# Layer norms' inverse deviation as one power on GpSimd, in a fused two-layer block

**Profile.** One profiled execution on the slowest core, in us unless ns is written; L12 is line 12 of the kernel. 1 busy time (PEld: TensorE's weight loads), 2 busy tenths in 40 slices (PEclk: granted clock), 3 DMA queues, 4 the chain that ended last, 5 costly groups with the idle time before them and its releaser, 6 DMA issues.

```text
span 107.6 us, 2204 instructions; the slowest of 8 cores (105.6 to 107.6 us)
## 1 busy us (share of the span) xinstructions
PE 90.6 (84%) x826; PEld 66.0 (61%) x826; DVE 59.4 (55%) x194; ACT 39.9 (37%) x108; POOL 13.9 (13%) x40
## 2 busy tenths in 40 slices
PE   6999796599999999907978695699797879999991
PEld 2444642399999999603523181398363337999990
DVE  0605387475333223692565768435755663877672
ACT  4746441281222224212103121258961336744220
POOL 4005843000000000094000000013600000000000
PEclk9999999999998889997699999999999999999999
DMA  1999999999999974999910000000000000000000
GB/s 50 228 245 317 294 311 353 320 381 311 314 207 296 310 200 150 326 329 384 375 79 6 0 0 0 0 0 0 0 6 6 0 3 0 6 0 0 0 0 24
DMA packets 3809, 15.69 MB, mean 146 GB/s; under 512 B 572, under 2 KB 1364, under 8 KB 3160
## 3 DMA queue, kind: packets, MB, share of 16 engines
q1 hardware_dynamic: 3800, 15.56, 45.8%
HBM read 15.50 MB, written 0.07 MB: 145 GB/s over the span
## 4 chain that ended last, share of the span: by engine, by line
PE 52%; DVE 25%; issue 7%; ACT 5%; DMA 4%; POOL 2%; SPq 1%; POOLq 1%; DVEq 0%
PE low L252 25%; PE high L252 21%; DMA zT<-in_zT 4%; DVE rw_ L836 3%; DVE xc L831 2%; DVE y L837 2%; DVE st L814 2%; PE high L265 2%; PE high L260 2%; POOL km L795 2%; PE low L260 2%; DVE mv L815 1%; DVE nv L817 1%; ACT L626 1%; ACT yT L583 1%
## 5 line engine op out<-in xcount | busy, mean ns | idle before, releaser
L252 PE MATMUL low<-yT,w 128*128 128x128 f32 x192 | 26.5, 285 | 0.2 <-ACT yT L583 0.2
L252 PEld LDWEIGHTS low<-yT,w 128*128 128x128 f32 x192 | 24.3, 200 | 0.7 <-ACT yT L583 0.5
L260 PE MATMUL high<-zero 128*128 128x512 bf16 x73 | 21.7, 426 | 0.9 <-POOL zero L725 0.9
L252 PE MATMUL high<-w,h 128*128 128x128 f32 x128 | 18.4, 282 | 0.0
L252 PEld LDWEIGHTS high<-w,h 128*128 128x128 f32 x128 | 16.4, 196 | 0.5 <-DVE h L919 0.2
L260 PEld LDWEIGHTS high<-zero 128*128 128x128 bf16 x73 | 7.7, 111 | 8.7 <-issue 3.5
L919 DVE TENSOR_TENSOR h<-s,low 128x512 f32<-128x512 f32 x8 | 5.5, 688 | 10.4 <-PE low L252 10.0
L631 ACT ACTIVATE s<-low 128x512 f32<-128x512 f32 x8 | 4.7, 597 | 14.3 <-PE low L252 14.3
L707 ACT ACTIVATE h<-low,att 128x128 f32<-128x128 f32 x21 | 7.1, 367 | 7.0 <-PE low L252 7.0
L260 PE MATMUL low<-zero 128*128 128x512 bf16 x30 | 8.3, 381 | 1.4 <-DVE x L982 1.2
L265 PE MATMUL high<-ident,y 128*128 128x128 f32 x7 | 2.3, 325 | 7.3 <-DVE y L837 7.3
(11 more groups left out here) (209 smaller groups left out, 119.0 us busy)
## 6 DMA issues: line engine op xcount, KB each, us to landing
w<-in_w SPq DMA_DIRECT2D x8, 768.0 KB, 17.1
w<-in_w SPq DMA_DIRECT2D x4, 1024.0 KB, 17.5
att<-in_att SPq DMA_DIRECT2D x1, 1689.5 KB, 30.2
dec<-in_dec SPq DMA_DIRECT2D x1, 653.5 KB, 8.7
zT<-in_zT SPq DMA_DIRECT2D x1, 514.0 KB, 4.8
z<-in_z SPq DMA_DIRECT2D x1, 512.0 KB, 5.7
last_row<-in_att SPq DMA_DIRECT2D x1, 512.0 KB, 28.9
norms<-in_norms SPq DMA_DIRECT2D x1, 384.0 KB, 25.4
```

The lines of the kernel that those rows point to most:

```text
L252: return pe.matmul(out, lhsT, rhs, start=start, stop=stop, skip_group_check=True)
L260: pe.matmul(bank[b], zero_bf, zeros, start=True, stop=True)
```

**Starting point.**

| | us |
|---|---|
| median of 3 runs (lowest, highest) | 108.72 (108.37, 109.31) |
| profiled execution, its own time | 109.69 |
| its span on the slowest core (core 5) | 107.6 |
| span of the other cores | 105.6 to 106.7 |
| TensorE matmul busy (share of the span) | 90.6 (84%), idle matmuls among it |
| VectorE, ScalarE, GpSimd busy | 59.4, 39.9, 13.9 |
| share of the chain that ended last | PE 52%, DVE 25%, issue 7%, ACT 5%, DMA 4%, POOL 2% |

**Task.**

```python
x = x + xattn0(_layernorm(x), ctx, ctx)        # gelu(x ctx^T) ctx, no softmax; ctx has 257 rows
x = x + attn0(_layernorm(x), Wk, Wv, Wr, Wo, ...)  # RWKV time mixing
x = x + ffn0(_layernorm(x), ...)               # shared + 7 routed swiglu experts, top 2
x = x + xattn1(_layernorm(x), ctx, ...)        # self-attention, norm, cross-attention, norm, relu ffn, norm
x = x + attn1(_layernorm(x), ...)              # 16-head attention with helical term
x = x + ffn1(_layernorm(x), ...)               # 16 relu experts, top 3

def _layernorm(x, axis=-1, eps=1e-05):
    m = jnp.mean(x, axis=axis, keepdims=True)
    v = jnp.var(x, axis=axis, keepdims=True)
    return (x - m) / jnp.sqrt(v + eps)

# attn0, inputs of the three projections, then the recurrence over time
k_in = hidden * time_mix_key + shifted * (1 - time_mix_key)   # v_in, r_in alike
out = r * rwkv @ Wo
# ffn0
out = silu(g) * up @ down_w.T ; combine = top-2 of softmax(logits), renormalised
```

**Patch.**

- `inverse_std` moves from ScalarE to GpSimd: `(var)^-0.5` in one operation. The variance already holds epsilon, since `bn_aggr` gets a third group of statistics with count 0, mean 0 and a sum of squares of D * EPS. The Newton step on VectorE goes.
- The exponential of the first router's shifted logits is a power of e on GpSimd, and the Silu table is loaded right behind the recurrence's last exponential.
- Of the mixed weights, those of Wk go from GpSimd to ScalarE, beside those of Wv; Wr's stay on GpSimd.
- On GpSimd the `proj` subtraction is cut from one 1024-column operation into four of 256, and stands behind norm 4.
- Idle matmuls: 7 for 6 ahead of norm 3's transpose, 6 for 7 ahead of norm 8's; the residual matmul of the recurrence's output stands behind the three projections.

```diff
-        xc = [sb(f"xc{k}", [P, D]) for k in range(9)]
-        st, mv = sb("st", [P, 6]), sb("mv", [P, 2])
-        nv, nr, ry, rw_, rs = (sb(n, [P, 1]) for n in ("nv", "nr", "ry", "rw_", "rs"))
-        eps = sb("eps", [P, 1])
+        xc = {k: sb(f"xc{k}", [P, D]) for k in (1, 2, 6, 8)}
+        st, mv, rs, half = sb("st", [P, 9]), sb("mv", [P, 2]), sb("rs", [P, 1]), sb("half", [P, 1])
...
-            keep_residual(bank[4][:, 0:D], 1)
             pe.wait_ge(feat_ready, 2)
             by_seq = lambda v: v.rearrange("p (b t) -> p b t", t=T)
             for g, k in enumerate((0, 1, 3)):
                 o = bank[k][:, 0:P]
-                if g == 1:
+                if g == 0:
+                    pe.wait_ge(r_mixk, 2)
+                elif g == 1:
                     pe.wait_ge(r_mixv, 2)
                 else:
-                    pe.wait_ge(r_mixw, g + 2)
+                    pe.wait_ge(r_mixr, 2)
                 mm(o, mixw[:, 2 * g, :], yT[1][:, :], True, False)
                 mm(by_seq(o)[:, :, 1:T], mixw[:, 2 * g + 1, :], by_seq(yT[1][:, :])[:, :, 0:T - 1], False, True)\
                     .then_inc(r_kvr, 1)
+            keep_residual(bank[4][:, 0:D], 1)
             idle(12)
...
-            idle(6)
+            idle(7)
...
-            def inverse_std():
-
-                count["norm"] += 1
-                act.wait_ge(var_ready, count["norm"])
-                step(act.activation(ry[:, :], mv[:, 1:2], ACT.Ln, bias=eps[:, :], scale=LN_UP ** -2))
-                act.activation(ry[:, :], ry[:, :], ACT.Exp, scale=-0.5).then_inc(inv_ready, 1)
...
             act.preload_act_table_set(LN_EXP)
             act.wait_ge(loaded["rwk"], 16)
+            act.activation(omt[:, :], rcol("tm"), ACT.Identity, bias=1.0, scale=-1.0).then_inc(r_omt, 1)
             act.activation(tdn[:, :], rcol("td"), ACT.Exp).then_inc(r_decay, 1)
-            inverse_std()
+            act.wait_ge(r_omt, 1)
+            for g, w, mixed in ((0, "Wk", r_mixk), (1, "Wv", r_mixv)):
+                for k, share in enumerate((rcol("tm", g, 1), omt[:, g:g + 1])):
+                    act.activation(mixw[:, 2 * g + k, :], rcol(w), ACT.Copy, scale=share).then_inc(mixed, 1)
             keep_x(bank[2][:, 0:D], 1)
-            act.wait_ge(r_omt, 1)
-            for k, share in enumerate((rcol("tm", 1, 1), omt[:, 1:2])):
-                act.activation(mixw[:, 2 + k, :], rcol("Wv"), ACT.Copy, scale=share).then_inc(r_mixv, 1)
             turned(yT[1][:, :], 2)
...
             act.activation(er[:, :], bank[3][:, 0:P], ACT.Exp, scale=-1.0).then_inc(r_er, 1)
-            inverse_std()
+            act.preload_act_table(ACT.Silu)
             keep_x(bank[4][:, 0:D], 2)
             turned(yT[2][:, :], 3)
-            act.wait_ge(m_shift, 1)
-            act.activation(ge[:, 0:NE0 - 1], shl[:, 0:NE0 - 1], ACT.Exp).then_inc(m_exp, 1)
-            act.preload_act_table(ACT.Silu)
...
+            def inverse_std(n):
+
+                pool.wait_ge(var_ready, n + 1)
+                pool.tensor_tensor(rs[:, :], mv[:, 1:2], half[:, :], ALU.pow).then_inc(inv_ready, 1)
 
             pool.memset(zero[:, :], 0.0).then_inc(zero_ready, 1)
-            pool.memset(eps[:, :], EPS / LN_UP ** 2).then_inc(eps_ready, 1)
+            pool.memset(half[:, :], -0.5)
+            pool.memset(st[:, 6:8], 0.0)
+            pool.memset(st[:, 8:9], D * EPS).then_inc(eps_ready, 1)
+            pool.memset(euler[:, :], EULER)
             pool.memset(summed[:, D:D + 1], 1.0).then_inc(one_ready, 1)
             pool.memset(y[7][:, D - 1:D], 1.0).then_inc(one_ready, 1)
             pool.memset(vb[:, :, :, :, :], 0.0).then_inc(h_vz, 1)
             for r in (mxr, numr, denr):
                 pool.memset(r[:, 0:1], 0.0)
             pool.memset(npast[:, :].rearrange("p (b t) -> p b t", t=T)[:, :, 0:1], -NEG).then_inc(r_first, 1)
-            step(pool.memset(omt[:, :], 1.0))
-
+
+            inverse_std(0)
             pool.wait_ge(loaded["rows4"], 16)
             pool.wait_ge(c_lastg, 1)
             pool.tensor_tensor(glm[:, :], gl[:, :], r4("seqmask"), ALU.mult).then_inc(c_lastm, 1)
 
+            inverse_std(1)
             pool.wait_ge(loaded["rwk"], 16)
-            pool.tensor_tensor(omt[:, :], omt[:, :], rcol("tm"), ALU.subtract).then_inc(r_omt, 1)
-            pool.wait_ge(r_omt, 1)
-
-            def mixed(g, w):
-                pool.tensor_scalar(mixw[:, 2 * g, :], rcol(w), rcol("tm", g, 1), None, ALU.mult).then_inc(r_mixw, 1)
-                pool.tensor_scalar(mixw[:, 2 * g + 1, :], rcol(w), omt[:, g:g + 1], None, ALU.mult).then_inc(r_mixw, 1)
-
-            mixed(0, "Wk")
             pool.wait_ge(r_decay, 1)
-            step(pool.tensor_scalar(tdn[:, :], tdn[:, :], -1.0, None, ALU.mult))
+            pool.tensor_scalar(tdn[:, :], tdn[:, :], -1.0, None, ALU.mult).then_inc(r_decay, 1)
+            pool.wait_ge(r_decay, 2)
             newseq = rcol("newseq").rearrange("p (a t) -> p a t", a=1).to_broadcast([P, B, T])
             pool.tensor_scalar(tdt[:, :].rearrange("p (b t) -> p b t", t=T), newseq, tdn[:, :], None, ALU.add).then_inc(r_bias, 1)
             pool.tensor_tensor(sb0[:, :], tdn[:, :], rcol("tf"), ALU.add).then_inc(r_bias, 1)
-            mixed(2, "Wr")
+            pool.wait_ge(r_omt, 1)
+            for k, share in enumerate((rcol("tm", 2, 1), omt[:, 2:3])):
+                pool.tensor_scalar(mixw[:, 4 + k, :], rcol("Wr"), share, None, ALU.mult).then_inc(r_mixr, 1)
 
...
+            inverse_std(2)
+            pool.wait_ge(m_shift, 1)
+            pool.tensor_tensor(ge[:, 0:NE0 - 1], euler[:, 0:NE0 - 1], shl[:, 0:NE0 - 1], ALU.pow).then_inc(m_exp, 1)
+
+            inverse_std(3)
+            inverse_std(4)
+            pool.wait_ge(tok_ready, 5)
             pool.wait_ge(loaded["norms"], 16)
             pool.wait_ge(loaded["b2_rows"], 16)
             pool.tensor_tensor(b2_rows[:, :], b2_rows[:, :], ncol("be2"), ALU.add).then_inc(b2_added, 1)
@@ -775,7 +755,9 @@
             pool.wait_ge(loaded["att"], 16)
             pool.wait_ge(loaded["last_row"], 32)
             rows = slice(0, P - 1)
-            pool.tensor_tensor(proj[rows, 0:2 * NG * P], acol("WqD", 0, 2 * NG * P)[rows], last_row[rows, 0:2 * NG * P], ALU.subtract)
+            for w in range(NG):
+                part = slice(2 * P * w, 2 * P * w + 2 * P)
+                pool.tensor_tensor(proj[rows, part], acol("WqD", 2 * P * w, 2 * P)[rows], last_row[rows, part], ALU.subtract)
             pool.tensor_tensor(proj[rows, 2 * NG * P:PROJ], acol("WvT")[rows], last_row[rows, 2 * NG * P:PROJ], ALU.subtract)\
...
+            for n in (5, 6, 7):
+                inverse_std(n)
...
             def moments(src):
 
                 count["norm"] += 1
-                step(dve.bn_stats(st[:, :], src))
+                step(dve.bn_stats(st[:, 0:6], src))
                 dve.bn_aggr(mv[:, :], st[:, :]).then_inc(var_ready, 1)
                 dve.wait_ge(var_ready, count["norm"])
-                step(dve.tensor_scalar(nv[:, :], mv[:, 1:2], EPS, -1.0 / NEWTON, ALU.add, ALU.mult))
 
             def normed(src, k, gamma, beta):
 
                 moments(src)
                 step(dve.scalar_tensor_tensor(xc[k][:, :], src, mv[:, 0:1], gamma, ALU.subtract, ALU.mult))
                 dve.wait_ge(inv_ready, count["norm"])
-                step(dve.scalar_tensor_tensor(rw_[:, :], ry[:, :], ry[:, :], nv[:, :], ALU.mult, ALU.mult))
-                step(dve.scalar_tensor_tensor(rs[:, :], rw_[:, :], 1.0, ry[:, :], ALU.add, ALU.mult))
                 return xc[k][:, :], rs[:, :], beta
 
             def layernorm(src, k, in_psum=False, width=D):
 
                 moments(src)
-                centred = dve.tensor_scalar(xc[k][:, :], src, mv[:, 0:1], nv[:, :], ALU.subtract, ALU.mult)
                 if in_psum:
-                    centred.then_inc(x_read, 1)
-                step(dve.reciprocal(nr[:, :], nv[:, :]))
-                dve.wait_ge(inv_ready, count["norm"])
-                step(dve.scalar_tensor_tensor(rw_[:, :], ry[:, :], ry[:, :], nr[:, :], ALU.mult, ALU.add))
-                dve.tensor_scalar(y[k][:, 0:width], xc[k][:, 0:width], rw_[:, :], ry[:, :], ALU.mult, ALU.mult).then_inc(tok_ready, 1)
+                    count["kept"] += 1
+                    dve.tensor_scalar(xc[k][:, :], src, mv[:, 0:1], None, ALU.subtract).then_inc(x_read, 1)
+                    dve.wait_ge(x_read, count["kept"])
+                    dve.wait_ge(inv_ready, count["norm"])
+                    dve.tensor_scalar(y[k][:, :], xc[k][:, :], rs[:, :], None, ALU.mult).then_inc(tok_ready, 1)
+                else:
+                    dve.wait_ge(inv_ready, count["norm"])
+                    dve.tensor_scalar(y[k][:, 0:width], src[:, 0:width], mv[:, 0:1], rs[:, :], ALU.subtract, ALU.mult).then_inc(tok_ready, 1)
```

More of the change, by code:

```diff
@@ L27 @@
 EPS = 1e-5
-LN_UP = 1.5
-NEWTON = 2 * LN_UP ** 3
+EULER = 2.718281828459045
 NE0, FF0, TOP0 = 8, 512, 2
@@ L130, in build @@
```

(29 more changed lines are left out.)

**Outcome.** New time over old: 0.967, so faster.

| | before | after |
|---|---|---|
| median us (lowest to highest) | 108.72 (108.37 to 109.31) | 105.22 (104.86 to 105.41) |
| ratio after/before, 95% interval | | 0.967 (0.962 to 0.972) |
| profiled execution, its time and its span | 109.69, 107.6 (core 5) | 105.12, 103.3 (core 2) |
| spans of the eight cores, their median | 105.6 to 107.6, 106.3 | 102.2 to 103.3, 102.55 |
| mean granted clock of the cores | 0.969 to 0.986 | 0.998 to 1.000 |

The kernel became 3.5 us faster; 5.7 us were forecast. In the experiments, on two chips, the kernel before took 114.2 us, with pairs of neighbouring cores at a mean granted TensorE clock of 0.86, which the traces of the other kernels show to be 0.81 from the expert loop to the end; so those runs are compared by how many pairs fell, and by the spans of the cores that kept the full clock.

The account below looks back on a forecast made before the run. A serial chain through the norms, with PE waiting for the normalised tile, was taken as the bound. Gains 3.0 + 0.7 + 2.4 - 0.5 + 0.3 + 0.3 = 6.2 us, less 0.5 us, gave 103.0 us, range 101.5 to 105.6.

Parts of the forecast that it names:

- The price of a power: Norms: one GpSimd one-column operation priced at 0.19 us plus 0.15 to 0.2 us hand-over, so y starts 0.5 us sooner.
- This term of 3.7 us: Norms 1, 2, 4, 5, 7, 8 together gain 3.0 us; norm 6, dropping two small operations too, gains 0.7 us.
- a dearer power: Eight norms on the chain: a GpSimd power of 1.6 us loses about 1.4 us each, 11 us in all, giving 114 us.
- The router: First router: the Silu table load (1.28 us) leaves the chain, but only 0.3 us is gained.
- Norm 3: Norm 3: gains 0.5 + 1.9 = 2.4 us as the 1024-column GpSimd subtraction moves behind norm 4 in pieces.
- 2.4 - 0.5 = 1.9 us: Norm 3's gain of 2.4 us, less 0.5 us for holding up VectorE before the second attention's maximum.
- The recurrence: Recurrence: mixing on ScalarE and later residual matmuls bring its start forward by 0.3 us beyond the norm.

**Why the prediction was right in direction and range, and which steps failed.**

The forecast was 103.0 us with a range of 101.5 to 105.6; 105.22 us was measured. The range held, but the sum behind it missed: a gain of 5.7 us was forecast and 3.5 came, and by far the largest term of the 3.5 was not in the sum. That the range held was luck: had the clock fallen in the kernel after as it fell in the kernel before, it would have taken about 107.2 us (an estimate: 105.2 and the 1.9 us of the expert loop), outside the range.

- **Main cause, not foreseen: the granted clock in the expert loop.** From the first expert product to norm 3 the cores took 21.76 us before and 19.82 after (between the median positions of eight cores), 1.94 of the 3.72 us by which the median core became faster. In the kernel before, all cores were granted 0.81 from about 31 us for 9 to 15 us; in the kernel after no core fell in any of its four runs. The clock is all of this term: in every traced kernel, whatever part of the change it had, a core that kept 1.00 through the loop took 19.82 to 19.84 us for it. On cores that kept the full clock the change is worth only about 1.7 us (median spans of 104.3 and 104.5 us before on two chips, 102.65 and 102.7 after). The Trainium skill ("TensorE: Matmul & The Clock Gate", "Seeing it yourself") describes a peak-current limit that grants an all-core kernel 13/16 of the clock, 81.2%. The 0.81 here agrees with it. It says that the whole die is taken: in the first comparison the four cores of a die did fall and recover together, but when the kernel after was run again pairs of cores fell (2 and 3 at 0.86 on the mean, 0 and 1 beside them at 1.00), so the measurement decides.
- **What kept the clock up.** The new GpSimd power in the router opens a pause of 0.60 us of TensorE ahead of the first down projection. On one chip, the kernel after with its router part undone took 112.0 us with 11 of 16 pairs fallen (pairs of neighbouring cores with a mean clock under 0.88), and with five small VectorE copies that open a pause of 1.11 us it took 105.9 us with none of 16. The kernel before fell in 23 of 24 pairs there, and with five such copies and a pause of 0.77 us in 9 of 24; on another chip 14 of 28 (cores 0 to 3 in each of seven runs) and none of 16. In all four comparisons of a kernel with and without a pause fewer pairs fell with it. It does not exclude the fall: the kernel after, with its own 0.60 us, run again beside a kernel before that fell in 23 of 28 pairs, lost 6 of 20 and took 112.2 us, the kernel before with the router's power alone (a pause of 0.70 us) lost 9 of 24 and took 114.9 us, and with the pause of 0.77 us, on the first of the two chips named here, at least one pair fell in each of six runs. Nothing therefore shows that the change's own pause kept all 16 pairs up in the first comparison: it is one candidate, and the chip and hour are another, since there the kernel before took 108.7 us and later 114.2. Whether it is the idle time or the later start of the loop's rest was not tried. The norms alone, with no pause, fell less often too (7 of 24 against 14 of 28).
- **The price of a power, mis-sized.** The prediction took 0.19 us, the duration of an addition of one column, and gained 0.5 us a norm. The power took 0.556 us. From the aggregate to y, norms 4, 5 and 7 each gained 0.17 to 0.19 us, norms 1, 2 and 8, whose statistics read PSUM, 0.23 to 0.24, and norm 6 0.41 instead of 0.7. This term of 3.7 us was therefore worth about 1.65 us. With the norms alone in the kernel before (norm 3's among them), full-clock cores went from 104.3 to 103.1 us, 1.2 less, since two new waits gave some back: for GpSimd's mixing in the recurrence, and for the 1024-column subtraction behind norm 3. The prediction named a dearer power, of 1.6 us and costing 11 us in all, as the strongest danger; a power cost a third of that, and the miss on this term is about 2 us.
- **The router, wrong in sign.** Removing the Silu table load from the chain was to gain 0.3 us. The power on seven columns took 1.50 us where ScalarE's exponential took 0.21, and VectorE waited 0.80 us for it. Putting the exponential and the table load back took the stretch from norm 2's aggregate to the first product from 5.98 to 5.42 us, and full-clock cores from 102.7 to 102.2 us; the part alone in the kernel before cost 0.6 us (104.5 to 105.1). The prediction had priced only the load that goes and not the operation that comes.
- **Norm 3, read on one core.** 1.9 us were taken from the profiled core, where the refinement stood still for 2.12 us under the 1024-column subtraction. That core is the one that lost most. On the four cores where the subtraction started at 40.4 to 41.7 us it was over before norm 3, which took 1.12 us from aggregate to y; on the four where it started at 44.9 to 46.2 us, norm 3 took 1.71, 1.81, 2.12 and 3.30. That is 1.68 us on the mean of the eight cores. With the subtraction alone moved, all eight took 1.11 or 1.12, 0.57 less on the mean, and about 0.4 us was given back behind norm 4; at full clock 104.3 went to 104.1. Of the forecast 2.4 - 0.5 = 1.9 us, the change as a whole brought 0.75 on the mean with the norm's own part (1.68 to 0.93) and lost about 0.4. The mechanism was right: two-input operations of VectorE wait for GpSimd's. The Trainium skill ("GPSIMD Engine Reference", "Key points") has the two engines share their SBUF interfaces, with contention for VectorE instructions with two SBUF inputs; this case's trace agrees, the reciprocal beside the subtraction took 0.15 us and the two-input refinement 2.12. What the move really removes is a tail: of the cores that had not fallen to 0.81, those with a mean clock near 0.98 (median span 106.0 us) went from 11 of 28 to 2 of 24, and the slowest core of the profiled runs stands 0.75 us above the median instead of 1.3.
- **The recurrence.** 0.3 us beyond the norm were forecast. From norm 1's aggregate to norm 2's the cores gained 0.33 us, of which 0.24 are norm 1's own, so 0.09 came. Moving Wk's mixing away from GpSimd matters more than that: with the norms moved and the mixing not, the scan of the recurrence began 3.49 us after norm 1's aggregate, 0.40 later than before, and with both 2.80 us.

**What to carry to other kernels.**

Price an operation by a row of the same operation: a row of the same shape but another function was out by a factor of 2.9, and by 7 against ScalarE's exponential on seven columns. Where a stall depends on when a transfer lands, read it on all cores: the profiled core is the slowest, and a move that takes off its excess takes less off the median. Before reading a gain as one of waits, compare the granted clock in each stretch: here 1.9 of 3.7 us came from a stretch that the diff does not touch, and the same kernel took 105.2 us in one comparison and 112.2 us in another.

**What the hardware showed that was not expected.**

- A kernel with 0.9 us of copies added ran 6.1 us faster (105.9 against 112.0 us), and its clock stayed at 1.00 behind the pause of TensorE of 1.11 us that they opened.
- The low grant can come to pairs of cores, and can last: in the first comparison's kernel before it came to all eight cores near 31 us for 9 to 15 us, and where it came in the later traces, to one to four pairs, it lasted from some point between 27 and 31 us to the end of the kernel, at a cost of about 7 us (102.15 against 109.3 us, medians of cores 4 to 7 and 0 to 3 in one run).
- How often and for how long it comes differs by chip and hour for the same kernel: no core of the kernel before had a mean below 0.96 in the profiled run of the first comparison, and 14 of 28, 23 of 28 and 23 of 24 pairs had one under 0.88 in the others.
- GpSimd's power took 556 ns for one column and 1,496 ns for seven, about 157 ns for each further column (an estimate from these two: 940 / 6).
- The 1024-column subtraction took 2.34 us in one piece and 2.87 us in four; its cost on VectorE moved with it, two operations with two SBUF inputs taking 0.54 and 0.70 us instead of 0.28 and 0.29.
